# Inverse softmax sums spread over the partitions by a matmul, and the scaling moved from GpSimd to VectorE

**Trace summary.** How to read it: one execution, slowest core, us unless ns; L and a number is a source line. 1 busy time by engine, 2 the same in 40 slices (tenths; PEclk the granted TensorE clock), 3 DMA queues, 4 the chain that set the end, 5 groups by cost and what they waited for, 6 DMA issues and landing times. The chain is left out here.

```text
span 1924.2 us, 30741 instructions
## 1 busy us (share of the span) xinstructions
PE 1507.4 (78%) x9197; PEld 868.6 (45%) x9199; DVE 972.1 (51%) x1697; ACT 645.9 (34%) x1058; POOL 992.8 (52%) x949
## 2 busy tenths in 40 slices
PE   2289998999799899979989999899846099989900
PEld 1154444444444444444444444444414087766700
DVE  5244444545344464534446454444325855766763
ACT  2034443444344344434434444344324122111100
POOL 0035556655555664645555566655630077727475
PEclk6579999999899999989989999999966599999955
DMA  3603223232223223222322323232324022646522
GB/s 95 262 1 17 14 13 17 13 15 15 14 13 15 15 13 18 13 14 14 17 13 13 17 13 17 13 15 15 17 12 133 3 67 86 191 139 166 157 74 57
DMA packets 113602, 87.66 MB, mean 46 GB/s; under 512 B 26240, under 2 KB 97440, under 8 KB 113440
## 3 DMA queue, kind: packets, MB, share of 16 engines
q1 hardware_dynamic: 101504, 55.37, 26.3%
q0 software_dynamic: 8192, 16.79, 3.1%
q10 hardware_dynamic: 3744, 13.50, 1.8%
HBM read 32.67 MB, written 35.65 MB: 36 GB/s over the span
## 5 line engine op out<-in xcount | busy, mean ns | idle before, releaser
L790 DVE TENSOR_REDUCE part_max<-ps_mx 128x2 f32<-128x1024 f32 (+3 forms) x384 | 367.8, 958 | 482.6 <-PE ps_mx L467 274.9
L692 ACT ACTIVATE probs_t<-ps_st 128x1024 f32<-128x1024 f32 (+3 forms) x384 | 311.3, 811 | 522.7 <-PE ps_st L447 476.6
L394 POOL TENSOR_TENSOR sums<-sums,probs_t 128x1024 f32<-128x1024 f32 (+3 forms) x256 | 415.7, 1624 | 59.8 <-POOL probs_t L377 36.2
L492 PE MATMUL ps_o<-probs_t,v_two 128*64 128x512 f32 (+3 forms) x1536 | 339.0, 520 | 12.1 <-POOL probs_t L377 12.1
L377 POOL TENSOR_SCALAR_AFFINE_SELECT probs_t<-probs_t 128x256 f32<-128x256 f32 x256 | 107.1, 418 | 260.7 <-ACT probs_t L692 260.6
L358 POOL TENSOR_TENSOR ot<-ot_raw,inv 128x512 f32<-128x512 f32 x64 | 81.2, 1269 | 255.4 <-DMA inv<-inv_row 255.2
L447 PE MATMUL ps_st<-q_hi,k_hi 64*128 64x512 f32 (+2 forms) x768 | 181.5, 469 | 13.2 <-issue 13.2
L1309 POOL DMA_INDIRECT sorted_h<-h,slot x128 | 122.8, 960 | 127.9 <-POOLq L981 89.2
L447 PEld LDWEIGHTS ps_st<-q_hi,k_hi 64*128 64x128 f32 x768 | 74.5, 191 | 235.4 <-issue 174.8
L1319 POOL DMA_INDIRECT fetched<-sorted_y,slot x128 | 123.1, 961 | 90.9 <-issue 38.4
L394 POOL TENSOR_TENSOR sums<-probs_t 128x768 f32<-128x768 f32 x64 | 134.9, 2108 | 67.4 <-ACT probs_t L692 67.3
(11 more groups left out here) (215 smaller groups left out, 2423.0 us busy)
## 6 DMA issues: line engine op xcount, KB each, us to landing
inv<-inv_row SPq DMA_DIRECT2D x128, 128.0 KB, 7.5
sorted_h<-zeros ACTq DMA_DIRECT2D x24, 512.0 KB, 5.5
rows<-sorted_h SPq DMA_DIRECT2D x48, 256.0 KB
sorted_y<-y_rows SPq DMA_DIRECT2D x48, 256.0 KB, 2.2
xs<-in_L_attn_x_BSE SPq DMA_DIRECT2D x4, 512.0 KB, 7.0
raw<-in_L_ffn_gate_w SPq DMA_DIRECT2D x8, 256.0 KB, 3.2
raw<-in_L_ffn_up_w SPq DMA_DIRECT2D x8, 256.0 KB, 3.7
raw<-in_L_ffn_down_w SPq DMA_DIRECT2D x8, 256.0 KB, 4.2
```

What stands on the lines that cost most here:

```text
L394: nc.gpsimd.tensor_tensor(total[:, :, off:BANK], before[:, :, off:BANK], slot[:, :, off:BANK], ALU.add).then_inc(added, 1)
L492: last = mm(ps_o[cols, off:BANK], v_two[:, p // 2 % 2, kb, p % 2, cols], probs_t[:, u % RING, hd, off:BANK], start=(kb == 0), stop=(kb == ...
L692: nc.scalar.activation(probs_t[:, u % RING, :, off:BANK], ps_st[:, u % 2, :, off:BANK], ACT.Exp).then_inc(exp_done, 1)
L790: nc.vector.tensor_reduce(part_max[:, :, m], ps_mx[:, :, 0:n], AX.X, ALU.max, negate=True).then_inc(max_done, 1)
```

**Starting point.**

| what | value |
| --- | --- |
| time, median of 3 runs | 1922.11 us (1920.88 to 1925.57) |
| profiled execution, its own time | 1925.97 us |
| its span | 1924.2 us |
| TensorE busy | 1507.4 us (78%) |
| VectorE busy | 972.1 us (51%) |
| ScalarE busy | 645.9 us (34%) |
| GpSimd busy | 992.8 us (52%) |
| the scaling on GpSimd, `ot<-ot_raw,inv` | 64 times, mean 1269 ns |
| the product with `w_o`, `ps_p<-ot,wot` | 128 matmuls, mean 780 ns, 93.4 us idle ahead of them |
| DMA `inv<-inv_row` | 128 transfers, median 7.5 us from issue to landing |

**Reference program.**

```python
logits_BSHM = jnp.einsum('BSHK,BMHK->BSHM', q_BSHK, k_BMHK) / math.sqrt(Kq)
probs_BSHM = jax.nn.softmax(logits_BSHM + mask, axis=3)
out_BSHK = jnp.einsum('BSHM,BMHK->BSHK', probs_BSHM, v_BMHK)
return jnp.einsum('BSHK,EHK->BSE', out_BSHK, w_o)
```

**Modification.** The inverse of the sums is split on VectorE into a float32r part and the rest (also float32r), which two DMAs write to two adjacent rows for each head. A matmul with a matrix of ones (`spread`) adds the two parts and spreads them over the 64 partitions of the head into `ps_p`; VectorE multiplies `ot_raw` by that bank. The DMA that spread the row over the partitions and the multiply on GpSimd go. `ps_p` is used in a new order: the spread of `ch` 0 in step 5 and its `output` in step 6 (before: `output` in step 5), the spread of `ch` 1 in step 7 and its `output` in step 8, `add_lanes` of `ch` 0 in step 9 instead of 7, and the products and evictions of steps 9 to 11 half a step later. `ot_raw` has one more buffer, and the first part of `split_max` is a minimum of two equal operands instead of a copy.

```diff
-        ot_raw, ot = sb("ot_raw", [P, CH, BANK]), sb("ot", [P, CH, BANK])
+        ot_raw, ot = sb("ot_raw", [P, 1 + 2, BANK]), sb("ot", [P, CH, BANK])
         sum_row, sum_col = sb("sum_row", [P, CH, BANK]), sb("sum_col", [P, CH, BANK // KQ])
-        inv_col, inv_row, inv = (sb("inv_col", [P, CH, BANK // KQ]), sb("inv_row", [P, CH, BANK]),
-                                 sb("inv", [P, CH, BANK]))
+        inv_col, inv_parts = sb("inv_col", [P, CH, BANK // KQ]), sb("inv_parts", [P, CH, 2, BANK // KQ], F32R)
+        inv_row, spread = sb("inv_row", [P, CH, BANK], F32R), sb("spread", [P, P], F32R)
...
+        inv_full, inv_steps = sem("inv_full"), sem("inv_steps")
+        col_in, row_in = [[sem(f"{name}{ch}") for ch in range(CH)] for name in ("col_in", "row_in")]
...
-                    by_lane = inv_row[0:P:KQ, ch, :].rearrange("a (i e) -> a i e", i=KQ)
-                    sp.dma_start(by_lane, inv_col[:, ch, :]).then_inc(row_in[ch], 16)
-                    sp.wait_ge(row_in[ch], it * 16 + 16)
-                    for rows in heads:
-                        one = inv_row[rows.start:rows.start + 1, ch, :].unsqueeze(1).to_broadcast([1, KQ, BANK])
-                        sp.dma_start(inv[rows, ch, :], one).then_inc(inv_in[ch], 16)
+                    for k in range(2):
+                        by_lane = f32(inv_row[k:P:KQ, ch, :]).rearrange("a (i e) -> a i e", i=KQ)
+                        sp.dma_start(by_lane, f32(inv_parts[:, ch, k, :])).then_inc(row_in[ch], 16)
...
                     it = b * PAIRS + r
@@ -350,27 +348,13 @@
                         pool.wait_ge(on, value)
                         pool.sem_inc(pool_waits, 1)
 
-                def scale_rows(it, ch):
-
-                    wait(inv_in[ch], it * 32 + 32)
-                    wait(raw_done, it * CH + ch + 1)
-                    wait(op_full, it * CH + ch + 1 - CH)
-                    nc.gpsimd.tensor_tensor(ot[:, ch, :], ot_raw[:, ch, :], inv[:, ch, :], ALU.mult).then_inc(ot_done, 1)
-
                 def one_pass(b, r, cur, nxt, prv, turn):
                     it = b * PAIRS + r
-                    if not cur and prv:
-                        for ch in range(CH):
-                            scale_rows(it - 1, ch)
                     for u in range(STEPS if cur else 0):
                         ch, kb = UNITS[u]
                         off = first_query(ch, kb)
                         slot = probs_t[:, u % RING]
                         total = sums[:, 0 if ch == 0 else 1 + r % 2]
-                        if prv and u == 1:
-                            scale_rows(it - 1, 0)
-                        if prv and u == 8:
-                            scale_rows(it - 1, 1)
...
+
+                def spread_inverse(it, ch):
+
+                    wait(row_in[ch], it * 32 + 32)
+                    mm(ps_p[:], spread[:], inv_row[:, ch, :], start=True, stop=True).then_inc(inv_full, 1)
...
                                 wait(qk_ready, it * 4 + 8)
                             else:
                                 wait(row_done, it * CH)
+                            spread_inverse(it - 1, 0)
+                        if i == 6 and prv:
                             output(it - 1, (r - 1) % PAIRS, 0)
-                        if i == 6 and closing:
+                        if i == 7 and prv:
+                            if closing:
+                                wait(x_done, b * CH + 1)
                             wait(acc_done, it * CH - 1)
-                            finish(0)
-                        if i == 9 and nxt:
+                            spread_inverse(it - 1, 1)
+                        if i == 8 and prv:
+                            output(it - 1, (r - 1) % PAIRS, 1)
+                        if i == 9 and cur:
                             if prv:
                                 wait(acc_done, it * CH)
-                            elif cur:
-                                wait(row_done, it * CH + 1)
                             else:
-                                wait(qk_ready, 4)
-                            turn_max(it + 1, 0)
+                                wait(qk_ready, it * 4 + 8)
+                            add_lanes(it, par, 0)
+                        if i == 10 and (filling or turn):
+                            wait(shift_done, it * CH + 3)
                         if i == 10 and filling:
-                            wait(v_done, v_base + 1)
-                            project_v((r + 1) % PAIRS, 1)
+                            project_v((r + 1) % PAIRS, 0)
                         if i == 10 and turn:
+                            wait(h_ready, b + 2)
+                            turn_h(0, ps_p)
+                        if i == 10 and closing:
+                            wait(acc_done, it * CH)
+                            if nxt:
+                                wait(shift_done, it * CH + 3)
+                            finish(1)
+                        if i == 11 and filling:
+                            wait(v_done, v_base + 2)
+                            project_v((r + 1) % PAIRS, 2)
+                        if i == 11 and turn:
                             wait(ht_ready, b * CH + CH + 1)
                             turn_h(1, ps_p)
-                        if i == 11 and filling:
-                            wait(v_done, v_base + 3)
-                            project_v((r + 1) % PAIRS, 3)
 
...
-                                wait(acc_done, it * CH - 2)
+                                wait(row_done, it * CH - 1)
                             add_lanes(it - 1, 1 - par, 1)
-                        if i == 7 and cur:
-                            if closing:
-                                wait(x_done, b * CH + 1)
-                            elif prv:
-                                wait(acc_done, it * CH - 1)
-                            else:
-                                wait(qk_ready, it * 4 + 8)
-                            add_lanes(it, par, 0)
-                        if i == 8 and prv:
+                        if i == 6 and closing:
+                            wait(acc_done, it * CH - 1)
+                            finish(0)
+                        if i == 9 and nxt:
                             if cur:
                                 wait(row_done, it * CH + 1)
                             else:
-                                wait(x_done, b * CH + 1)
-                            output(it - 1, (r - 1) % PAIRS, 1)
-                        if i == 9 and filling:
-                            wait(shift_done, it * CH + 3)
-                            project_v((r + 1) % PAIRS, 0)
-                        if i == 9 and turn:
-                            wait(shift_done, it * CH + 3)
-                            wait(h_ready, b + 2)
-                            turn_h(0, ps_p)
-                        if i == 9 and closing:
-                            wait(acc_done, it * CH)
-                            if nxt:
-                                wait(shift_done, it * CH + 3)
-                            finish(1)
+                                wait(qk_ready, 4)
+                            turn_max(it + 1, 0)
                         if i == 10 and filling:
-                            wait(v_done, v_base + 2)
-                            project_v((r + 1) % PAIRS, 2)
+                            wait(v_done, v_base + 1)
+                            project_v((r + 1) % PAIRS, 1)
+                        if i == 11 and filling:
+                            wait(v_done, v_base + 3)
+                            project_v((r + 1) % PAIRS, 3)
...
-                def raw_out(it, ch):
+                def raw_out(it, par, ch):
                     wait(pv_full, it * STEPS + (CT if ch == 0 else STEPS))
-                    wait(ot_done, it * CH + ch + 1 - CH)
-                    nc.scalar.copy(ot_raw[:, ch, :], ps_o[:]).then_inc(raw_done, 1)
+                    wait(ot_done, it * CH + ch + 1 - CH * (2 - ch))
+                    nc.scalar.copy(ot_raw[:, 2 if ch else par, :], ps_o[:]).then_inc(raw_done, 1)
...
                             shift_out(it, 1)
+                        if i == 9 and cur:
+                            sum_out(it, 0)
                         if i in (10, 11) and filling:
-                            v_out(v_base, buf, (i - 10) * 2 + 1)
-                        if i == 10 and turn:
-                            ht_high(b * CH + CH, 1, ps_p[:])
+                            v_out(v_base, buf, (i - 10) * 2)
+                        if i in (10, 11) and turn:
+                            ht_high(b * CH + CH, i - 10, ps_p[:])
                         if i == 9 and nxt:
                             shift_out(it + 1, 0)
                         if i == PV_AT + CT - 1 and cur:
-                            raw_out(it, 0)
+                            raw_out(it, par, 0)
                         if i == PV_AT - 1 and prv:
-                            raw_out(it - 1, 1)
```

(57 more changed lines are left out.)

**Effect.** New time over old: 0.9594, so faster.

The changed kernel takes 1843.12 us (median of 4 runs, 1839.55 to 1845.15) against 1921.49 us of the kernel before: a ratio of 0.9594, with a 95% interval from 0.9569 to 0.9619. The profiled execution took 1844.2 us, its span is 1842.3 us.

A forecast was written before the change was run, and what follows sets the result against it. The prediction took TensorE to set the attention's time, with one large wait a pass. Its sum was 1922 - 79 (wait) - 52 (low clock) + 18 (spreads) + 7 (VectorE's tiny operations) = 1816 us, between 1785 and 1852.

The forecast's parts named there:

- The main cause: Attention, second product with w_o: TensorE's wait for rows GpSimd scales late, 79.0 us in 30 passes, goes.
- The spreads: Added on TensorE: 64 spreading matmuls of 512 columns in float32r, 0.28 us each, 18 us in all.
- The step that failed: Step 6: two tiny VectorE operations before the maxima may lengthen TensorE's 15.5 us wait; 7 us allowed.
- The prediction's way to 1945 us: GpSimd's adds hold both step 6 operations 2.3 us each; step 8's wait and low clock stay; slower: chance 0.04.
- The term that was mis-sized by it: Low clock, 0.57 in the 4 us behind each old wait: 1.7 us in 30 passes, 52 us taken off.
- A term too small: TensorE's waits: 79 us off for the late scaled rows, 7 us added for the maxima in step 6.

**Why the prediction was right on the whole, and wrong in three of its terms.**

Forecast were 1816 us, between 1785 and 1852; measured were 1843.12 us. The way and the cause were right; the gain is 78 us instead of 106 us, 28 us less.

- **The main cause, as forecast: a slow hop left the chain that held TensorE.** The kernel before held TensorE once a pass, 2.6 us each, for rows that GpSimd could scale only when a DMA of 128 KB had landed. Over the whole attention TensorE waited 93.4 us for these rows, and 3.4 us in the changed kernel, at its end alone. The hop itself is what counted. With the DMA issued again but unused the kernel took 1848.18 us, and with the spread waiting for it 2093.83 us, in a single run. With 62 useless multiplies of the old size put back on GpSimd (64 had gone) it took 1848.47 us. Neither the traffic nor GpSimd's load is where the gain came from. The new order of `ps_p` was not undone alone. The product that waited, that of the second half, stands in step 8 in both kernels, in the changed one earlier in the step, and it has as many buffers as before; so the order gave its rows no more time.
- **The spreads, as forecast.** They were put at 0.28 us each and 18 us in all; the starts of the matmuls show 0.28 us in the pass that was read.
- **The step that failed: where GpSimd and VectorE would meet, and what it would cost.** The prediction looked for the meeting in step 6, where it allowed 7 us for VectorE's tiny operations. One of the two was held there, for a median of 2.11 us, as one was before (2.27 us), but TensorE's wait for the part maxima (those of a block of scores, which VectorE takes) fell from 15.5 to 6.5 us. The prediction's way to 1945 us, in which both are held and the multiply comes too late, did not come: the second took 0.18 us, and the multiply ended 1.0 us ahead of its product. What cost time was a meeting between steps 1 and 2, in an operation that the change does not touch. GpSimd's first add of a pass had been late because the multiply ahead of it waited for the DMA. With that gone the add starts earlier, and VectorE's minimum of two operands in SBUF, 0.156 us before, takes 1.25 us, until the add ends. (The minimum right behind it, which the change put in for a copy, took 0.32 instead of 0.17 us.) TensorE then waits 1.1 us a pass for the turned maxima, 36.4 us over the whole attention against 4.0 us before. With that add held back until VectorE has split the maxima, both were back at 0.16 and 0.17 us, the wait was down to 0.9 us in all, and the kernel took 1774.83 us. The new meeting thus costs 68 us, almost as much as the change gains.
- **The term that was mis-sized by it: the clock.** Forecast was that 52 us of low clock behind the old waits would come back. TensorE's busy time in the attention, with 18 us of spreads added, would then have fallen by 34 us; it rose by 7 us, so 11 us came back. In the changed kernel the granted clock still falls behind some of the new waits of 1.1 us, to 0.57 over the 4 us behind one of them. With the meeting undone, busy time fell by 29 us against the kernel before, which is 47 us back beside the 18 us of spreads. The size was nearly right for a pass without the new wait; what was missed is that a shorter wait in the same pass can cost the clock too.
- **A term too small, in the other direction.** Idle time was to fall by 79 us and rise by 7 us; it fell by 85 us in spite of 32 us more of waits for the turned maxima, so 117 us of other idle time went, 45 us more than forecast. The 79 us counted the one wait in the steady passes alone. With the ends it was 93.4 us, of which 90 us went; waits for GpSimd's masked probabilities (12.1 us before, 0.4 us after), for the part maxima (9 us less) and some for which the profile shows no cause (7 us less) went too.

That the time lies in the stated range is in part luck. The new wait (32 us) and the clock that did not come back (41 us) made 73 us that the sum did not have; the 45 us of idle time that it had not counted either took back more than half. Without them the time would have been some 1888 us, outside the range.

On the meeting itself the Trainium skill, page "SBUF — State Buffer", section "Who interferes with whom", states that a VectorE instruction with two SBUF inputs contends with a GpSimd instruction that reads SBUF. The Trainium skill, same page, section "Summary: rules for kernel authors", adds that of two such instructions the one that issues second is fully blocked until the first has finished. The trace agrees: the minimum that started 0.58 us into a GpSimd add of 1.82 us ended 0.01 us after it.

**What to carry to other kernels.**

When a change takes a wait from an engine, write down for each instruction that stood behind that wait when it will run now, and what runs then on the engines that share something with it: here GpSimd's adds came earlier and stretched a VectorE operation on TensorE's path from 0.16 to 1.25 us. Tiny VectorE operations with two SBUF operands, in a chain that the main engine waits for, should be set against GpSimd's long operations; one wait on an engine with idle time can keep them apart: here it cost 1.97 us of GpSimd's idle time in a pass and gained 68 us. And read what a wait costs from the busy time too: with a wait of 5.8 us put into each pass, the same matmuls took 59 us longer in all.

**What the runs showed of the hardware that was not expected.**

Waits of equal length did not have the same consequence for the clock, even with the same work ahead of them. Two waits of 1.13 us in the changed kernel stand in neighbouring passes. In the 6.15 us ahead of either, TensorE was busy for 5.77 us, in 44 matmuls, at full clock. Behind the wait that ends at 617.45 us the granted clock stays at full speed, 2.4 GHz; behind the one that ends at 656.28 us it averages 0.57 over 4 us, so that most of them ran at the lower level, 1.2 GHz. Windows ahead of each wait, in it and behind it (length, busy, granted clock):

```profile
610.17:616.32 6.15, 5.77 (x44) 1.00 0.02 1
616.32:617.45 1.13, 0.00 (x1) 1.00 0.00 0
617.45:621.45 4.00, 4.00 (x27) 1.00 0.00 0
649.00:655.15 6.15, 5.77 (x44) 1.00 0.02 2
655.15:656.28 1.13, 0.00 (x0) 1.00 0.00 0
656.28:660.28 4.00, 4.00 (x12) 0.57 0.00 0
```

What decides between the two cases was not tried.
